# The wait for the relation weights moved to the first table, norms and tables two groups of columns further up

## The chip, the cores and the metric

The kernel runs on one core of one Trainium2 chip. The time is device microseconds for the whole kernel; the median of three runs before the change was 2759.0 us (2754.98 to 2760.86).

## The reference

Two graph layers over 6250 nodes of 256 features and 106,250 edges (self loops included), each with a residual and a layer norm:

```
y  = x @ w1                                    # layer 1
x1 = layernorm(x + relu(x @ w0 + segment_sum(y[src], dst)))
h_all = einsum('nf,rof->rno', x1, W)           # layer 2: 8 relations, 8 heads of 32
scores = leaky(h_all[etype, src] . attn_src + h_all[etype, dst] . attn_dst)
w  = exp(scores - amax[dst]); w = w / (segment_sum(w, dst) + 1e-12)
out = layernorm(x1 + segment_sum(h_all[etype, src] * w, dst))
```

## The kernel before

Everything is float32. The 6250 nodes make 25 buckets of 256 (two tiles of 128). The program is written per engine, with semaphores between the engines; each engine works through its own instructions strictly in the order in which they are written.

First (to about 250 us in the profile) `y = x @ w1` goes to DRAM (`y_d`), `x @ w0` stays on chip as the start of the sums, and the edges are sorted by bucket into 856 columns of 128 edges.

Then the stage that the change touches, called the column stage here. It runs over 214 groups of four columns (`NG`). For a group c:
- GpSimd gathers the 128 rows of `y_d` of each column, 4 indirect DMAs (L1303), into one of five buffers (`RING`); it waits for TensorE to be done with group c - 5.
- ScalarE makes the group's one-hot matrices (L1461, L1465).
- TensorE multiplies one-hots and rows (`sum_columns`, L1687): 8 calls, which the profile shows as 16 matmul instructions. It waits for the gathers, the one-hots and VectorE's sum before.
- VectorE adds the four PSUM results to the sums of the bucket (L777).

Between the groups stand other steps, each at a group number that every engine computes for itself. `done_at(t)` is the last group with columns of the t-th bucket in order of work; there is one such bucket about every nine groups, and the last two both end at group 213. The steps of bucket t, counted from `done_at(t)`: VectorE adds x and takes the statistics at +1 (`node_sums`, L786 to L796); GpSimd raises the variance to the power -0.5 at +7 (L1326); VectorE normalises at +8 (L805) and SP stores the result to `x1_d` (`keep_nodes`, L1209), whose queue also carries the loads of x and eight stores of 903 KB to `kl_d` (L1189); TensorE transposes at +9 (`turn_nodes`, L1726; the last bucket: +13) and ScalarE copies one group later (L1491); ten table units follow from +10 on (last bucket: +19), `9 * k // 10` groups apart. A unit (`table_unit`) multiplies a node tile by 512 columns of the relation weights W^T (L1737), or by the 128 columns of small score weights (L1740); ScalarE copies each out one group later (L1503, L1506, L1507). After the five units of a tile ScalarE issues its store of 1 MB to `ha_d` (L1512). The order of the loop ends with 25 rounds without columns (`LATE`).

The store buffer of a tile is `h_out` alone up to tile `LONE`, and ScalarE waits for the previous tile's store before the first copy of the next. Behind `LONE` three buffers take turns; two of them lie over the gather ring, so that they are free only after the last column. `LONE` is computed from the first bucket whose units all stand behind the last column.

W^T (2 MB) is loaded by SP (L1140) after nine loads of edge rows. TensorE waits for it (L1744) before the first column. TensorE also computes the small score weights right after group 1 (`small_weights`, L1697), which ScalarE copies before it makes the one-hots of group 2.

The second layer starts when the last store to `ha_d` has landed: GpSimd gathers rows of `ha_d` (L1348) in 55 batches.

Of the kernel before, what the change touches and what calls it, by code (L numbers as in the profile page):

```python
# [21 lines left out]
def graph_layers(nc, x, xT, src, dst, etype, w0, w1, W, WT, attn_src, attn_dst, out):  # L22
# [38 lines left out]
    BK = NT // 2  # L61
# [40 lines left out]
    with ExitStack() as ctx:  # L102
# [308 lines left out]

        def turn_at(t):

            return done_at(t) + (9 if t < BK - 1 else 13)

        LATE = 25
        assert all(done_at(t) < NG for t in range(BK)) and done_at(BK - 2) == NG - 1

        def unit_at(t, k):

            return done_at(t) + (10 if t < BK - 1 else 19) + 9 * k // 10

        def units_of(t):

# [3 lines left out]
        def _(v):  # L428
# [385 lines left out]
            for g in range(NG + LATE):  # L814
                if g < NG:
                    if g % 4 == 0:
                        some = min(16, COLS - 4 * g)
                        v.load(bucket_regs[0:some], bucket_row[0:1, 4 * g:4 * g + some])
                        bucket = [v.snap(r, min_val=0, max_val=BK - 1) for r in bucket_regs[0:some]]
                    add_columns(g, bucket[4 * (g % 4):4 * (g % 4) + 4])  # L820
                if g == AT["rows"]:
                    edge_rows()
                if g == AT["tiles"]:
                    step_tiles()
                if AT["tiles"] < g <= AT["tiles"] + BLK:
                    step_tiles_of(g - AT["tiles"] - 1)
                if g == AT["local"]:
                    step_places()
                if AT["turn"] < g <= AT["turn"] + 2 * BLK and (g - AT["turn"]) % 2 == 0:
                    turned_places((g - AT["turn"]) // 2 - 1)  # L830
                if g == AT["edges"]:
                    edge_features()
                if g == AT["borders"]:
                    borders()
                if g == AT["whole"]:
                    whole_steps()
                if g == AT["links"]:
                    link_rows()
                for t in range(BK):
                    if g == done_at(t) + 1:  # L840
                        node_sums(t, jobs[t])
                    if g == done_at(t) + 8:
                        normalise(t)


# [249 lines left out]
        def _(sp):  # L1095
# [117 lines left out]
            for c in range(NG + LATE):  # L1213
                if c == AT["rows"]:
                    store_rows()
                if c == AT["tiles"] + BLK:
                    store_step_tiles()
                if c == AT["edges"]:
                    last_edges()
                if c == AT["borders"]:  # L1220
                    first_steps()
                if c == AT["whole"]:
                    store_links()
                if AT["whole"] < c <= AT["whole"] + 2 * H and (c - AT["whole"]) % 2 == 0:
                    store_kl((c - AT["whole"]) // 2 - 1)
                if c == AT["links"]:
                    store_levels()
                for t in range(BK):
                    if c == max(0, done_at(t) - 8):
                        load_nodes(t)  # L1230
                    if c == done_at(t) + 8:
                        keep_nodes(t)
            sp.wait_ge(kl_kept, 16 * H)
            sp.wait_ge(near_kept, 16)
# [55 lines left out]
        @block.gpsimd  # L1290
        def _(g):
            g.iota(it_i, [[1, KR]], base=0, channel_multiplier=0).then_inc(iotas, 1)
            g.iota(pt_i, [[0, 1]], base=0, channel_multiplier=1).then_inc(iotas, 1)

            node_bound = g.snap(g.to_reg(NP_ - 1))
            row_bound = g.snap(g.to_reg((NP_ - P) * R - 1))

            def gather_columns(c):
                if c >= RING:
                    g.wait_ge(segs0, 4 * (c - RING) + 4)  # L1300
                for u in range(4):
                    k = 4 * c + u
                    g.indirect_dma_start(rows0[c % RING][:, u, :], None, y_d,  # L1303
                                         bass.IndirectOffsetOnAxis(ap=y_idx[:, k:k + 1], axis=0),
                                         bounds_check=node_bound, oob_is_err=True).then_inc(gath0[c % RING], 16)

            def gather_step_rows():
                g.wait_ge(setup, SU["tiles"])
                g.wait_ge(rows_stored, 16)
                for b in range(BLK):  # L1310
                    g.indirect_dma_start(step_f[:, b, :], None, edge_rows_d,
                                         bass.IndirectOffsetOnAxis(ap=i_i[:, b:b + 1], axis=0),
                                         bounds_check=KP - 1, oob_is_err=True).then_inc(step_rows, 16)

            g.wait_ge(goes_made, 1)
            g.tensor_tensor(jumps, jumps, wd[:, 1, :].unsqueeze(1).to_broadcast([P, WW, BK]), ALU.mult).then_inc(goes_made, 1)

            for h in range(2):
                g.wait_ge(y_stored[h], 16 * ((ITN + 1 - h) // 2))
            g.wait_ge(y_ready, 1)  # L1320
            def inverse_deviation(t):
                par = t % 2
                g.wait_ge(veps_made, t + 1)
                if t >= 2:
                    g.wait_ge(xn_made, 2 * t - 2)
                g.tensor_tensor(rstd[par][:, :], veps[par][:, :], minus_half[:, :], ALU.pow).then_inc(rstd_made, 1)  # L1326

            for c in range(NG + LATE):
                if c < NG:
                    if 4 * c <= OH < 4 * c + 4:  # L1330
                        g.wait_ge(y_ready, 2)
                    gather_columns(c)
                if c == AT["gather"]:
                    gather_step_rows()
                for t in range(BK):
                    if c == done_at(t) + 7:
                        inverse_deviation(t)

            g.wait_ge(h_stored, 16 * (NT - 1))
            ha_rows = ha_d.rearrange("n (r w) -> (n r) w", w=AW)  # L1340

            def gather(b, s):
                for q in range(4):
                    g.wait_ge(segs, B * b + 4 * q + 4)
                    g.sem_inc(pool_turns, 1)
                    for u in range(4):
                        k = 4 * q + u
                        g.indirect_dma_start(rows[s][:, k, :], None, ha_rows,  # L1348
                                             bass.IndirectOffsetOnAxis(ap=idx_t[:, B * b + k:B * b + k + 1], axis=0),
                                             bounds_check=row_bound, oob_is_err=True).then_inc(gath[s][q], 16)  # L1350

            g.wait_ge(begun, 1)
            for b in range(NB):
                gather(b, b % 4)


            def finish(it):
                n = it % 4
                g.wait_ge(aggr_made, 2 * (ITN + it) + 2)
                if it >= 4:  # L1360
                    g.wait_ge(fin_made, 2 * it - 6)
                g.tensor_scalar(veps_at[n], moments_at[n][:, :, 1], LN_EPS, None, ALU.add).then_inc(rstd_made, 1)  # L1362
                g.tensor_scalar(minus_mean[n], moments_at[n][:, :, 0], -1.0, None, ALU.mult).then_inc(rstd_made, 1)
                g.wait_ge(rstd_made, ITN + 4 * it + 1)
                g.tensor_tensor(rstd_at[n], veps_at[n], minus_half[:, :], ALU.pow).then_inc(rstd_made, 1)  # L1365
                g.wait_ge(rstd_made, ITN + 4 * it + 3)
                g.tensor_tensor(shift[n], minus_mean[n], rstd_at[n], ALU.mult).then_inc(rstd_made, 1)  # L1367

            for it in range(ITN):
                finish(it)  # L1370
# [225 lines left out]
        def _(t):  # L1596
# [133 lines left out]
            def table_unit(job, n, h, q):  # L1730
                par = job % 2
                t.wait_ge(xts_made, job + 1)
                if n >= 2:
                    t.wait_ge(unit_copied, n - 1)
                for c in range(DC):
                    if q < 4:
                        mm = t.matmul(ps[:, 4 + n % 2, :], lhsT=xts[par][:, h, c, :],  # L1737
                                      rhs=wT_sb[:, c, 512 * q:512 * q + 512], start=(c == 0), stop=(c == DC - 1))
                    else:
                        mm = t.matmul(ps[:, 4 + n % 2, 0:2 * RH], lhsT=xts[par][:, h, c, :], rhs=wab[:, c, :],  # L1740
                                      start=(c == 0), stop=(c == DC - 1))
                mm.then_inc(unit_made, 1)

            t.wait_ge(wT_in, 16)  # L1744
            unit = 0
            for c in range(NG + LATE):
                if c < NG:
# [138 lines left out]
```

## Time and profile before

| | us |
|---|---|
| median of three runs | 2759.0 |
| profiled execution | 2753.04 |
| its span | 2751.2 |

```profile
PE 2309.0 (84%) x9936; PEld 1645.4 (60%) x9936; DVE 1940.0 (71%) x4273; ACT 1637.1 (60%) x3465; POOL 1841.7 (67%) x1875
```

The line gives each engine's busy time, share of the span and instructions: PE is TensorE (PEld its weight loads), DVE VectorE, ACT ScalarE, POOL GpSimd; SP, which only issues DMAs, is not counted. TensorE looks busiest, but matmuls are pipelined and their ends modelled, and the share averages stages with different limits. A suffix q (SPq, ACTq) marks an instruction of the engine's queue. An idle time is given in brackets with what ended it; "issue" means that the engine waited for nothing that the profile shows.

### The profile page before, as it was taken

The numbers are of one execution on the slowest core, as the hardware profiler recorded it, in microseconds if no ns is written. First come the engines' busy times: TensorE is split into PE (matmuls) and PEld (weight loads), VectorE is DVE, ScalarE is ACT, GpSimd is POOL, SyncE is SP. The second block draws the span as 40 slices with busy tenths as digits, with TensorE's granted clock in tenths as the row PEclk, the third lists the DMA queues.
The fourth block names the chain that finished last, engine by engine and source line by source line (L and its number), as shares of the span: only waits on it lengthen the run. The fifth ranks groups of instructions, "written<-read, shape, count | busy, mean of one in ns | idle before, by whom it ended". The sixth has DMA issues, their size and how long they took to land. (4 is left out here: it accounts for less than half of the span.)

```text
span 2751.2 us, 38107 instructions
## 1 busy us (share of the span) xinstructions
PE 2309.0 (84%) x9936; PEld 1645.4 (60%) x9936; DVE 1940.0 (71%) x4273; ACT 1637.1 (60%) x3465; POOL 1841.7 (67%) x1875
## 2 busy tenths in 40 slices
PE   8796788999999999999987677777778878787775
PEld 3364666677777777777764555555555555555541
DVE  9895576555555555555552688888888888888887
ACT  4563455566666666666654566666666666666643
POOL 1002677777777777777762777777777777777735
PEclk9797899999999999999998698889888887889888
DMA  5202346764444444444464444554454445454535
GB/s 158 62 22 86 109 133 140 224 195 160 154 161 152 161 148 147 158 153 163 153 137 160 138 138 138 142 146 138 138 144 145 138 138 149 139 139 138 143 90 159
DMA packets 177777, 387.53 MB, mean 141 GB/s; under 512 B 42669, under 2 KB 106867, under 8 KB 171042
## 3 DMA queue, kind: packets, MB, share of 16 engines
q0 software_dynamic: 83888, 233.09, 30.4%
q1 hardware_dynamic: 86626, 99.05, 12.0%
q10 hardware_dynamic: 7056, 52.99, 4.9%
q8 instruction: 86, 1.41, 0.2%
q14 instruction: 121, 0.99, 0.1%
HBM read 302.96 MB, written 82.03 MB: 140 GB/s over the span
## 5 line engine op out<-in xcount | busy, mean ns | idle before, releaser
L1303 POOL DMA_INDIRECT region<-y_d,edge_z x856 | 875.2, 1022 | 472.1 <-issue 235.1
L1348 POOL DMA_INDIRECT region<-ha_d,idx_t x880 | 892.5, 1014 | 310.8 <-issue 228.9
L777 DVE TENSOR_TENSOR nodes<-ps,nodes 128x512 f32 x856 | 591.7, 691 | 501.8 <-PE ps L1687 384.7
L1687 PE MATMUL ps<-region 128*128 128x256 f32 x3424 | 795.0, 385 | 75.4 <-DMA region<-y_d,edge_z 22.9
L1687 PEld LDWEIGHTS ps<-region 128*128 128x128 f32 x3424 | 651.2, 193 | 250.6 <-issue 122.6
L1803 PE MATMUL ps<-region 128*128 128x264 f32 x1760 | 623.6, 485 | 160.0 <-DVE nodes L895 118.9
L1803 PEld LDWEIGHTS ps<-region 128*128 128x128 f32 x1760 | 350.9, 226 | 358.0 <-DVE nodes L895 239.4
L895 DVE TENSOR_TENSOR nodes<-ps,nodes 128x264 f32 x880 | 372.2, 423 | 54.2 <-DVE nodes L895 43.5
L1461 ACT ACTIVATE region<-iota_n,edge_z 128x256 f32<-128x256 f32 x856 | 364.7, 499 | 52.9 <-PE ps L1687 48.9
L1737 PE MATMUL ps<-region,edge_z 128*128 128x512 f32 x784 | 363.0, 592 | 4.0 <-ACT edge_z L1491 2.7
L1503 ACT COPY region<-ps 128x512 f32<-128x512 f32 x196 | 114.6, 586 | 341.6 <-PE ps L1737 290.8
L1786 PEld LDWEIGHTS ps<-edge_z,region 128*128 128x128 f32 x1760 | 258.5, 219 | 66.6 <-issue 51.6
L1556 ACT ACTIVATE region<-region,ones 128x512 f32<-128x512 f32 x220 | 158.8, 722 | 233.0 <-PE ps L1803 227.8
L1786 PE MATMUL ps<-edge_z,region 128*128 x1760 | 262.5, 300 | 28.9 <-issue 19.1
L1549 ACT ACTIVATE region<-iota_row,local_t 128x128 f32<-128x128 f32 x880 | 277.6, 386 | 0.0
L884 DVE TENSOR_TENSOR region<-region,ps 128x1024 f32<-128x1024 f32 x220 | 265.1, 1205 | 0.0
L1465 ACT ACTIVATE region<-region,ones 128x1024 f32<-128x1024 f32 x214 | 246.0, 1150 | 7.0
L1737 PEld LDWEIGHTS ps<-region,edge_z 128*128 128x128 f32 x784 | 146.9, 189 | 125.3 <-issue 114.0
L1542 ACT ACTIVATE region<-region,part 128x512 f32<-128x512 bf16 x220 | 155.4, 706 | 22.8 <-PE ps L1786 14.9
L1545 ACT ACTIVATE region<-region,ones 128x512 f32<-128x512 f32 x220 | 158.8, 722 | 7.1
L938 DVE TENSOR_TENSOR region<-region 128x128 f32<-128x128 f32 x55 | 16.1, 293 | 156.4 <-DMA region<-ha_d,idx_t 156.4
L1820 PE MATMUL ps<-ident,region 128*128 128x128 f32 x55 | 25.1, 457 | 93.7 <-DVE region L940 93.7
(265 smaller groups left out, 1857.6 us busy)
## 6 DMA issues: line engine op xcount, KB each, us to landing
ha_d<-region ACTq DMA_DIRECT2D x49, 1056.0 KB
region<-near_d SPq DMA_DIRECT2D x55, 512.0 KB, 5.4
region<-ha_d,idx_t POOLq DMA_INDIRECT x880, 2.9
region<-y_d,edge_z POOLq DMA_INDIRECT x856, 2.9
edge_z<-level_d SPq DMA_DIRECT2D x55, 136.0 KB, 3.7
kl_d<-region SPq DMA_DIRECT2D x8, 903.0 KB
edge_z<-kl_d SPq DMA_DIRECT2D x55, 129.0 KB, 2.7
y_d<-edge_z SPq DMA_DIRECT2D x25, 256.0 KB, 3.2
```

Source lines behind the costliest of these rows:

```text
L777: v.tensor_tensor(into, ps[:, u, :], into, ALU.add).then_inc(added0, 1)
L884: v.tensor_tensor(rows[s][:, 4 * q:4 * q + 4, 0:D].rearrange("p u (h d) -> p u h d", h=H), rows[s][:, 4 * q:4 * q + 4, 0:D].rearrange("p u ...
L895: v.tensor_tensor(acc[:, ds(tile * AW, AW)], ps[:, u, 0:AW], acc[:, ds(tile * AW, AW)], ALU.add).then_inc(added, 1)
L1303: g.indirect_dma_start(rows0[c % RING][:, u, :], None, y_d, bass.IndirectOffsetOnAxis(ap=y_idx[:, k:k + 1], axis=0), bounds_check=node_bou ...
L1348: g.indirect_dma_start(rows[s][:, k, :], None, ha_rows, bass.IndirectOffsetOnAxis(ap=idx_t[:, B * b + k:B * b + k + 1], axis=0), bounds_ch ...
L1461: last = a.activation(sel0[c % SEL][:, u, :], iota_n[:, :], ACT.Abs, bias=y_local[:, 4 * c + u:4 * c + u + 1], scale=-1.0)
L1465: a.activation(sel0[c % SEL].rearrange("p u n -> p (u n)"), sel0[c % SEL].rearrange("p u n -> p (u n)"), ACT.Relu, bias=ones[:, 0:1], scal ...
L1549: last = a.activation(apart[q % 2][:, u, :], iota_row[:, :], ACT.Abs, bias=local_t[:, ds(B * b + 4 * q + u, 1)], scale=-1.0)
L1687: mm = t.matmul(ps[:, u, h * D:(h + 1) * D], lhsT=sel0[c % SEL][:, u, h * P:(h + 1) * P], rhs=rows0[c % RING][:, u, :], start=True, stop=True)
L1737: mm = t.matmul(ps[:, 4 + n % 2, :], lhsT=xts[par][:, h, c, :], rhs=wT_sb[:, c, 512 * q:512 * q + 512], start=(c == 0), stop=(c == DC - 1))
L1786: mm = t.matmul(ps[:, 5 + q // 2, at_col:at_col + RH], lhsT=st[q][:, u, :], rhs=b_sb[:, ds(tile[u] * RH, RH)], start=True, stop=True)
L1803: t.matmul(ps[:, u, 0:AW], lhsT=sel[q][:, u, :], rhs=rows[b % 4][:, 4 * q + u, :], start=True, stop=True).then_inc(segs, 1)
```

## The change

All group numbers from the norm on move up by two (GpSimd's power by one, the last bucket's transposes by four, its units by three), the units' spacing goes from `9 * k // 10` to `8 * k // 10`, and the wait for W^T goes from ahead of the loop into the first table unit. `LONE` follows from `unit_at` and goes from 43 to 45.

```diff
         def turn_at(t):
-            return done_at(t) + (9 if t < BK - 1 else 13)
+            return done_at(t) + (7 if t < BK - 1 else 9)
...
         def unit_at(t, k):
-            return done_at(t) + (10 if t < BK - 1 else 19) + 9 * k // 10
+            return done_at(t) + (8 if t < BK - 1 else 16) + 8 * k // 10
...
-                    if g == done_at(t) + 8:
+                    if g == done_at(t) + 6:
                         normalise(t)
...
-                    if c == done_at(t) + 8:
+                    if c == done_at(t) + 6:
                         keep_nodes(t)
...
-                    if c == done_at(t) + 7:
+                    if c == done_at(t) + 6:
                         inverse_deviation(t)
...
             def table_unit(job, n, h, q):
                 par = job % 2
                 t.wait_ge(xts_made, job + 1)
+                if n == 0:
+                    t.wait_ge(wT_in, 16)
...
-            t.wait_ge(wT_in, 16)
             unit = 0
             for c in range(NG + LATE):
```

## Rows read from the trace of the kernel before

**Rows 1.** The page: costliest groups (count, busy us, mean ns), DMA issues (median landing).
```profile
L1303 POOL DMA_INDIRECT region<-y_d,edge_z x856 | 875.2, 1022 | 472.1 <-issue 235.1
...
region<-y_d,edge_z POOLq DMA_INDIRECT x856, 2.9
```

**Rows 2.** View of L1303, whole span: idle before it until (us, times).
```profile
  issue: 235.1, 777
...
  PE ps L1687: 40.2, 78
```

**Rows 3.** Timeline of 225 to 345 us: start, length, engine, line [idle before].
```profile
250.81 1.29 POOL L1303 DMA_INDIRECT region<-y_d,edge_z x1 [196.83 <-DVE edge_z L661]
...
269.96 9.68 PE L1687 MATMUL ps<-region 128*128 128x256 f32 x32 [21.07 <-DMA region<-WT_in]
...
279.47 2.75 PE L1697 MATMUL ps<-nodes,edge_z 128*128 128x16 f32 x24
...
291.29 12.72 PE L1687 MATMUL ps<-region 128*128 128x256 f32 x48 [3.46 <-issue]
...
297.35 1.01 POOL L1303 DMA_INDIRECT region<-y_d,edge_z  x1 [9.74 <-PE ps L1687]
...
318.26 1.01 POOL L1303 DMA_INDIRECT region<-y_d,edge_z  x1 [5.13 <-PE ps L1687]
```

**Rows 4.** View of L1303 from 560 to 1428 us: idle until.
```profile
  PE ps L1687: 15.8, 54
```

**Rows 5.** Timeline of a steady stretch, 700 to 712 us.
```profile
703.37 0.34 ACTq L1512 DMA_DIRECT2D ha_d<-region  x1
...
706.03 1.88 PE L1737 MATMUL ps<-region,edge_z 128*128 128x512 f32 x4
...
707.75 3.63 PE L1687 MATMUL ps<-region 128*128 128x256 f32 x16
...
708.26 0.59 ACT L1503 COPY region<-ps 128x512 f32<-128x512 f32 x1 [1.62 <-DMA ha_d<-region]
...
711.21 1.88 PE L1737 MATMUL ps<-region,edge_z 128*128 128x512 f32 x4
```

**Rows 6.** DMA view: gather queue from 250.8 to 266 and to 268 us; W^T.
```profile
q0 software_dynamic: 373, 1.03, 20.3%
...
q0 software_dynamic: 530, 1.46, 25.2%
...
region<-WT_in SPq DMA_DIRECT2D x1, 2048.0 KB, 12.3
```

**Rows 7.** Windows: length, busy us of PE, PEld, DVE, ACT, POOL; granted clock, DMA share, GB/s.
```profile
270.00:276.00 6.00, 6.00 (x16) 4.83 (x17) 1.94 (x3) 0.00 (x0) 4.56 (x5) 0.58 0.38 117
560.00:1400.00 840.00, 825.59 (x3333) 612.30 (x3332) 485.35 (x780) 544.83 (x1028) 650.95 (x644) 1.00 0.48 157
```

**Rows 8.** Timeline at the first bucket's variance.
```profile
344.37 0.42 DVE L796 TENSOR_SCALAR veps<-moments 128x2 f32<-128x2 f32 x1
```

**Rows 9.** Timeline of the last columns and what follows, 1430 to 1484 us.
```profile
1430.55 3.33 PEld L1687 LDWEIGHTS ps<-region 128*128 128x128 f32 x16 [2.03 <-DMA region<-y_d,edge_z]
...
1435.99 3.33 PEld L1687 LDWEIGHTS ps<-region 128*128 128x128 f32 x16 [0.82 <-DMA region<-y_d,edge_z]
...
1440.01 0.60 PE L1726 MATMUL ps<-ident,edge_z 128*128 128x128 f32 x4
...
1442.09 7.14 PE L1737 MATMUL ps<-region,edge_z 128*128 128x512 f32 x16 [1.48 <-ACT edge_z L1491]
...
1445.78 0.74 DVE L805 TENSOR_SCALAR edge_z<-edge_z,moments,rstd 128x256 f32<-128x256 f32 x2 [0.26 <-POOL rstd L1326]
...
1457.39 0.60 PE L1726 MATMUL ps<-ident,edge_z 128*128 128x128 f32 x4
...
1482.98 0.35 ACTq L1512 DMA_DIRECT2D ha_d<-region  x1
```

**Rows 10.** View of L1503, ScalarE's copy of a table unit: idle until.
```profile
  DMA ha_d<-region: 50.8, 20
```

## Prediction

> **What bounds the kernel now.** I read the page's costliest groups first, then the line of the first layer's gathers (who made GpSimd wait), then the timeline of three places: the start of the columns, a steady stretch, and the end.
>
> In the page the first layer's 856 gathers take 1022 ns each on GpSimd and their landing a median of 2.9 us [rows 1]. The gather's own view splits the idle time before them: 777 times nothing but issue (235.1 us, 0.30 each), and 78 times TensorE, 40.2 us [rows 2]. A gather thus costs about 1.32 us and a group of four 5.26. Of the 40.2 us, 78 x 0.30 = 23.4 is the same issue time; only 16.8 us are true waits for a free buffer of the ring. Two of them make up most: 9.74 and 5.13 us, at 297.35 and 318.26 us [rows 3]. From 560 us on the TensorE share is 15.8 us in 54 times, 0.29 each: none is a true wait [rows 4]. So from about 560 us to the last column the stage runs at GpSimd's own pace. TensorE needs less: 16 matmuls of a group take 3.46 us (707.75 to 711.21), a 512-column table unit 1.72 (706.03 to 707.75) [rows 5]. Over a table's nine groups that is 9 x 3.46 + 8 x 1.72 and about 1.3 for the two small units and the transposes, 46.2 us, against 9 x 5.26 = 47.3 on GpSimd, its power operation not counted.
>
> Two ends therefore matter: whatever lets GpSimd skip a ring wait early moves the whole stage, and whatever follows the last column moves the start of the second layer. The middle is worth nothing unless it makes GpSimd wait.
>
> **The wait for W^T at the start.** TensorE stands at its wait until 269.96 although gathers started at 250.81 [rows 3]; the load took 12.3 us [rows 6]. The 32 matmuls of groups 0 and 1 then take 9.68 us, the second 16 about 3.63 of it, so group 1 starts at 276.0. The small weights follow (279.47), ScalarE copies them and only then makes the one-hots of group 2, which TensorE starts at 291.29. Its end frees the buffer that GpSimd waits for at 297.35 [rows 3]. That chain hangs on group 1's start alone.
>
> Without the wait group 0 starts when its rows are there. A group is 4 x 128 KiB, two are 1.05 MB. The gather queue has moved 1.03 MB by 266 us and 1.46 MB by 268, beside the edge rows and W^T [rows 6]. I take 268.0 for group 1 and, from the same pace, 261 for group 0. Group 0 runs at the low clock: the first stretch after the wait shows a granted 0.58, mostly the 1.2 GHz level [rows 7], and 9.68 - 3.63 = 6.05 us for 16 matmuls, so it ends at 267.1, ahead of group 1's rows. Group 1: 276.0 - 268.0 = **8.0 us** earlier, and with it 291.29, 297.35 and 318.26. GpSimd would reach the first of these waits free of the ring at 297.35 - 9.44 = 287.9, the buffer is free at 289.35: it still waits 1.4 us, so all 8.0 pass on, there and at the wait of 318.26, whose 4.8 us stay. Bounds: group 1 as slow as group 0 did at half clock costs 2.4 more (5.6 us gained); a landing of 2.9 us, the page's median, would put it behind a half-clock group 0 that starts at 258, at 264 (12.0 gained; the two waits hold 14.3). Between 5.6 and 12.0 I stay at 8.0, since the bytes are of this very stretch.
>
> A rule to weigh here, of the Trainium skill, DMA: Bandwidth & Descriptors, "Issuing engines are not separate DMA queues": transfers started by different engines end up on the same 16 DMA engines and interleave. It speaks against the full gain, because the gathers share with the load that TensorE no longer waits for. By the rule the 8.0 holds, without it the 12.0; the bytes per queue agree with the rule.
>
> The wait reappears in the first table unit, now in group 16. W^T has landed some 90 us before. All of TensorE's queue stands behind it, but it costs nothing; it would cost only if that load had not landed by 360 us.
>
> **Norms and tables two groups up.** Per table these move: two normalising operations on VectorE, one 256 KB store on SP, one power operation on GpSimd (by one group only), four transposes, one ScalarE copy, ten units with their copies and two 1 MB stores on ScalarE's queue. Nothing is added. What each could wait for:
> - GpSimd's power operation waits for VectorE's variance at the group after the table's last. The first table is tightest: variance written at 344.37 + 0.42 = 344.8 [rows 8]; in the new place GpSimd reaches it after group 14's gathers, about 345.1 in this trace's time. 0.3 us of margin, and both ends move together. Later GpSimd is at most five groups ahead; then VectorE needs two sums (0.9 us each) and some 2 us of statistics after the buffer's release, 3.8 us, against 5.26 for the four gathers. 0 us, with at most 1 us for the first table.
> - SP's node store passes two groups up, ahead of one of the first layer's eight kl stores and behind the others; the stores come in bursts either way. 0, give or take the below.
> - The unit pattern 9k//10 had one double group per table, 8k//10 has two, and a gap of two groups instead of one before the next table. A double group is 3.46 + 3.44 = 6.9 us on TensorE, 1.6 over GpSimd's 5.26; the sparse groups beside it give it back (3.9). ScalarE waits for its output buffer once per table instead of up to twice. That touches GpSimd only where it is ring-bound, before 560 us, whose remaining true waits are some 2 us. I take 0, bounds -2 and +2.
>
> **The tail.** Before, all ten units of table 22 come after the last column. TensorE takes group 213 at 1435.99, straight behind its rows' landing, ends 3.73 later, transposes table 22 (1440.01), waits for the copy, starts its units at 1442.09 and transposes table 23 at 1457.39 [rows 9]. The norms of tables 23 and 24 are ready at 1446.5 (1445.78 + 0.74), so they are not the bound.
> After, transposes and units 0 and 1 of table 22 stand ahead of group 213. Group 212 starts at 1430.55: 1430.55 + 3.46 + 3.44 = 1437.45, so group 213 starts 1.46 late and ends at 1440.9. Six large and two small units are left: 6 x 1.72 + 2 x 0.43 = 11.2, to 1452.1. But the bound LONE goes from tile 43 to 45: tile 45 now shares one output buffer with tile 44 and must wait for its store. In the steady stretch the copy behind a store comes 4.89 us after its issue (703.37 to 708.26) [rows 5]. On TensorE the third unit of tile 45 needs the first one copied: store about 1 after the small unit, 4.89 to the copy, 0.59 for it, 6.5, against 3.9 unhindered: 2.7 us of stall. Transposes of table 23: 1454.8 instead of 1457.39, **2.6 us**. From there to the last store (1482.98) the order is as before. Bounds: no stall, 5.3; a store as long as twice the usual, -2.3.
>
> **Sum.** -8.0 - 2.6 + 0 = -10.6 us against the profiled execution: 2753.04 (span 2751.2) goes to 2742.4. The median of the runs, 2759.0, is 6 above that; the difference applies to it: 2748.4, I say **2748.5**.
>
> **Rivals.**
> 1. Only the start pays (18%): the tail's store waits eat the 2.6 us, or the doubles delay group 213. For it: ScalarE waited for such stores 20 times before, 2.5 us each [rows 10]. 2759.0 - 8.0 = 2751.
> 2. More comes through (22%): group 1 nearer 264, the ring waits of 500 to 560 us gone with the wider gap between tables, less stall in the tail. 9.5 + 2 + 4 = 15.5: 2743.5.
> 3. The change doesn't move GpSimd (8%): the ring is held by something that does not shift, such as VectorE's edge preparation behind the 318.26 wait. Only the tail is left: 2756.5. Against: VectorE there follows TensorE's group 3.
> 4. Slower (4%): the sparse groups (one small unit, then only transposes) leave TensorE idle so long that its clock falls to 1.2 GHz in each table; then the stage turns TensorE-bound. It has 47.3 - 46.2 = 1.1 us to spare per table; it decides from 1.1 + 10.6/24 = 1.5 us lost per table. At 3 us lost, 24 x 1.9 - 10.6 = +35: 2794. Against: the idle left is 1.4 us per group, and groups with one small unit are there now, at a granted 1.00 from 560 to 1400 us [rows 7].
> 5. The forecast (48%).
>
> Whatever moves under 0.2% (5.5 us) can't be told from no change here. Faster: 48 + 18 + 22, less what scatter takes, 0.84; same 0.12; slower 0.04. The range reaches from rival 2 with a little scatter to rival 3: 2741 to 2756.
>
> **What would show it.** TensorE's first columns near 261 and group 2 near 283; true ring waits of GpSimd of about 9 us in all instead of 16.8; last first-layer gather near 1419; table 23's transposes about 20 us after it lands minus 2.6; the second layer's first gather some 10 us earlier; its own stage unchanged. Wrong if GpSimd shows a wait at the power operation in many tables, if granted clock leaves 1.0 in the middle, or if group 2 starts after 288.

## The result, and the profile after

The changed kernel takes 2751.92 us in the median of 8 runs (2748.38 to 2754.81), the kernel before 2759.32 (2754.98 to 2761.88, also 8). The ratio is 0.9974 with a 95% interval of 0.9963 to 0.9985: 7.2 us less, where 10.6 were forecast. The profiled execution of before (2753.04) was faster than all eight of its runs and that of after (2753.87) one of its slower ones, so the two spans say nothing of the gain; each stage is compared from its own first gather, and with a second trace of either kernel where it matters (the repeats among the experiments).

The page of the changed kernel, its span and the costliest group, against [rows 1]:

```profile
span 2752.1 us, 38106 instructions
L1303 POOL DMA_INDIRECT region<-y_d,edge_z x856 | 877.6, 1025 | 468.8 <-issue 242.5
```

Its view of L1303 over the whole span (idle before it until: us, times), against [rows 2]:

```profile
  issue: 242.5, 803
  PE ps L1687: 30.0, 52
```

Before, 78 waits were put down to TensorE with 40.2 us; now 52 with 30.0. Less 0.30 of issue each, the true waits fell from 16.8 to 14.4 us. The forecast was 9. So the stage behind the first layer's gathers was moved by the start, and something took most of that away again.

The timeline of the start (start, length, engine, line, [idle before, what ended it]), against [rows 3]:

```profile
260.85 5.38 PE L1687 MATMUL ps<-region 128*128 128x256 f32 x16 [12.36 <-DMA region<-y_d,edge_z]
266.81 3.73 PE L1687 MATMUL ps<-region 128*128 128x256 f32 x16 [0.58 <-DMA region<-y_d,edge_z]
270.37 2.75 PE L1697 MATMUL ps<-nodes,edge_z 128*128 128x16 f32 x24
283.73 12.81 PE L1687 MATMUL ps<-region 128*128 128x256 f32 x48 [3.46 <-issue]
```

TensorE no longer waits for W^T: it starts group 0 as its rows land (260.85, not 269.96), group 1 at 266.81 instead of 276.0, and group 2 at 283.73 instead of 291.29. That is 9.2 us at group 1, of which 7.6 reach group 2.

GpSimd's gathers in the same trace, those that waited longest for TensorE:

```profile
289.89 1.01 POOL L1303 DMA_INDIRECT region<-y_d,edge_z  x1 [2.65 <-PE ps L1687]
...
310.72 1.01 POOL L1303 DMA_INDIRECT region<-y_d,edge_z  x1 [5.06 <-PE ps L1687]
...
477.20 1.02 POOL L1303 DMA_INDIRECT region<-y_d,edge_z  x1 [3.21 <-PE ps L1687]
...
518.80 1.01 POOL L1303 DMA_INDIRECT region<-y_d,edge_z  x1 [3.14 <-PE ps L1687]
```

The wait of 9.74 us at 297.35 has become 2.65, that of 5.13 stays at 5.06: the start's gain is on GpSimd, 7.1 us at group 18, counted from each kernel's first gather. It is 6.6 at group 30. Then two waits that the kernel before did not have, at groups 38 and 45, cost 2.9 and 2.8 us, and at group 60 only 0.7 us of the gain are left. Two of before's own waits (groups 47 and 52, 0.4 and 1.6 us) are gone, which is in that sum. In this trace the last gather of the layer is issued at 1426.0, before at 1426.8; counted from each kernel's first gather, that is 0.4 us earlier.

### The profile page after: what moved, and what is told of

The parts are those of the page before. It is cut to its first block and busy times, and to the rows that moved or that the text cites. A ratio compares the mean times of both kernels' runs of the same rounds, so it can differ in the third digit from the quotient of the medians.

```text
span 2752.1 us, 38106 instructions
## 1 busy us (share of the span) xinstructions
PE 2301.1 (84%) x9936; PEld 1642.0 (60%) x9936; DVE 1938.4 (70%) x4273; ACT 1639.6 (60%) x3465; POOL 1846.5 (67%) x1875
## 5 line engine op out<-in xcount | busy, mean ns | idle before, releaser
L1303 POOL DMA_INDIRECT region<-y_d,edge_z x856 | 877.6, 1025 | 468.8 <-issue 242.5
L1503 ACT COPY region<-ps 128x512 f32<-128x512 f32 x196 | 114.7, 587 | 342.1 <-PE ps L1739 302.4
L1542 ACT ACTIVATE region<-region,part 128x512 f32<-128x512 bf16 x220 | 155.4, 706 | 22.9 <-PE ps L1787 14.9
```

What stands on the lines that cost most here:

```text
L1303: g.indirect_dma_start(rows0[c % RING][:, u, :], None, y_d, bass.IndirectOffsetOnAxis(ap=y_idx[:, k:k + 1], axis=0), bounds_check=node_bou ...
```

## Experiments

**1. The two halves apart.** The wait alone:

```diff
@@ table_unit
                 t.wait_ge(xts_made, job + 1)
+                if n == 0:
+                    t.wait_ge(wT_in, 16)
@@ ahead of the column loop
-            t.wait_ge(wT_in, 16)
```

> Only the wait for W^T moves into the first table unit; norms and tables stay as before. Theory A (the start's 7.5 us are kept unless table units fall into the stretch of slow gathers): group 2 starts near 283.7, GpSimd's lead of 7.5 us over before is still 6 to 8 us at the last gather (issued near 1419), the tail is as before, time -6 to -9 us against before. Theory B (the slow gathers around 430 to 500 us hold the ring at fixed places whatever the tables do): GpSimd's lead falls to 0 to 2 us by group 60 here too, time 0 to -3 us.

The other half alone, all of the diff's other edits with the wait left ahead of the columns:

```diff
-            return done_at(t) + (9 if t < BK - 1 else 13)
+            return done_at(t) + (7 if t < BK - 1 else 9)
-            return done_at(t) + (10 if t < BK - 1 else 19) + 9 * k // 10
+            return done_at(t) + (8 if t < BK - 1 else 16) + 8 * k // 10
...
```

> Only norms and tables move up; TensorE still waits for W^T ahead of the columns. Theory A: new ring waits of GpSimd at groups 38 to 45, 3 to 6 us in all, of which 1 to 2 us come back at groups 47 and 52; the last columns some 3 us later, the tail 1 to 4 us shorter; time -2 to +4 us against before. Theory B: no new ring waits, the tail alone shows: -1 to -4 us.

And both kernels as they are, on the same chip:

> The changed kernel once more, for a second trace. If what the first trace shows at groups 38 to 45 (ring waits of 3.2 and 3.1 us, GpSimd's lead down from 7.5 to 1 or 2 us) belongs to the schedule, it is there again at the same groups. If it was chance, the lead is 4 us or more at group 60. Time -6 to -9 us against before.

> The kernel before once more, as a control: time within 0.1% of before; its second trace shows how far the second layer's length and the last columns scatter between two executions of one program. I expect the second layer to differ by up to 4 us and the last gather's issue by up to 3 us.

Measured against one set of runs of before (2757.87): wait only 2746.40, ratio 0.9966 (0.9953 to 0.9979); tables only 2762.86, 1.0020 (1.0010 to 1.0029); the changed kernel again 2749.99, 0.9974 (0.9965 to 0.9983); before again 2757.96, 1.0005 (0.9996 to 1.0014). The last says what such a comparison can tell from nothing: two sets of runs of one kernel came out 0.0005 apart (1.4 us), with an interval of 0.0009 to either side.

So the wait alone makes all of the gain, and theory A of its expectation holds. Moving the tables up without the wait's change costs 0.2%, as theory A says there. On top of the wait's change the ratios differ by 0.08% the same way, but their intervals overlap, so the times do not show that cost; the traces show where it arises. In the trace of tables only GpSimd meets the same two waits, where W^T is still waited for as before:

```profile
485.41 1.03 POOL L1303 DMA_INDIRECT region<-y_d,edge_z  x1 [3.24 <-PE ps L1687]
...
526.86 1.01 POOL L1303 DMA_INDIRECT region<-y_d,edge_z  x1 [2.92 <-PE ps L1687]
```

Since the start of the columns is unchanged there, the waits at groups 38 and 45 belong to the tables' new place and not to the earlier start. The second trace of the changed kernel has both too (3.0 and 3.0 us).

The second trace of the kernel before shows how far its start scatters:

```profile
268.97 9.90 PE L1687 MATMUL ps<-region 128*128 128x256 f32 x32 [20.45 <-DMA region<-WT_in]
...
299.86 1.01 POOL L1303 DMA_INDIRECT region<-y_d,edge_z  x1 [12.58 <-PE ps L1687]
```

TensorE starts 1.0 us earlier than in [rows 3] and GpSimd's first wait is still 2.8 longer. Between TensorE's start and that wait lie the 64 small matmuls for the small weights, from L1697's first to ScalarE's first copy behind them: 8.4 us in the first trace (279.47 to 287.87), 11.3 in this one, 9.9 and 9.6 in the two of the changed kernel, 10.1 and 9.9 in the two of wait only. The mean granted clock of that stretch was 0.85 in the first trace and 0.62 in this one.

This matters for every comparison with one trace. The table gives when GpSimd issues the first gather of a group, in us behind its very first one (read from the timelines of L1303):

| trace | group 18 | group 30 | group 60 | last gather |
|---|---|---|---|---|
| before | 112.1 | 185.8 | 350.1 | 1175.9 |
| before again | 115.2 | 188.8 | 356.3 | 1182.7 |
| tables only | 115.3 | 189.4 | 359.2 | 1187.1 |
| changed | 105.0 | 179.1 | 349.3 | 1175.6 |
| changed again | 105.3 | 179.3 | 349.6 | 1175.8 |
| wait only | 106.9 | 180.7 | 347.2 | 1173.7 |
| wait only again (experiment 4) | 105.1 | 178.7 | 343.4 | 1169.5 |

The first trace of before is ahead of its second by 3.1 us at group 18 and by 6.8 at the last gather (the expectation allowed 3); of what is added between, 2.4 us are the wait at group 47, 0.4 us in the first trace and 2.9 in the second. The second layer differs by 0.5 us only.

**2. Which of the table edits makes the waits.** The changed kernel with before's spacing of the units inside a table:

```diff
-            return done_at(t) + (8 if t < BK - 1 else 16) + 8 * k // 10
+            return done_at(t) + (8 if t < BK - 1 else 16) + 9 * k // 10
```

> The changed kernel with the units' spacing back at 9k//10: the wait and the two groups stay moved, the second double group per table goes. If the shift by two groups makes the new ring waits at groups 38 and 45 (table work pulled ahead of groups 33 to 40, where TensorE has no slack), they are still there, 4 to 6 us together, and the time is -6 to -8 us against before. If the double groups make them, they fall under 1.5 us together and the time is -9 to -12 us.

The kernel before with the wait moved and the new spacing only, tables and norms in their old place:

```diff
-            return done_at(t) + (10 if t < BK - 1 else 19) + 9 * k // 10
+            return done_at(t) + (10 if t < BK - 1 else 19) + 8 * k // 10
```

> Only the wait moved, plus the spacing 8k//10 at the old place of norms and tables. If the shift is to blame: as with the wait alone, -8 to -10 us, ring waits at 38 and 45 under 1.5 us together. If the double groups are: ring waits of 4 us and more between groups 36 and 55 beyond the wait alone's, -4 to -7 us.

The changed kernel with the first six tables at the old place, then one and two groups up:

```diff
+        def off(t):
+            return 10 if t < 6 else 9 if t < 8 else 8
...
-            return done_at(t) + (8 if t < BK - 1 else 16) + 8 * k // 10
+            return done_at(t) + (off(t) if t < BK - 1 else 16) + (9 if t < 5 else 8) * k // 10
```

> The wait moved; norms and tables stand as before up to the fifth bucket, go to 8k//10 and nine groups at the sixth to eighth, and stand as in the changed kernel from the ninth bucket on (group 79). If the loss lies in the place (groups 29 to 45) alone, GpSimd's gain of the start stays as with the wait alone (ring waits at 38 and 45 gone) and the shorter tail comes on top: -10 to -13 us. If the moved tables cost anywhere in the stage, -6 to -8 us.

Measured against before at 2757.41: old spacing in the new place 2748.36, 0.9969 (0.9957 to 0.9981); new spacing in the old place 2747.85, 0.9962 (0.9948 to 0.9976); first tables late 2747.88, 0.9960 (0.9947 to 0.9974). The times of the three are within 0.5 us and cannot be ranked; the traces can. True waits of GpSimd behind group 30, by group: changed kernel 38, 45 and two small ones, 6.5 us; old spacing in the new place 45 (2.0) and two small ones, 2.7 us, the one at 38 gone; first tables late 47 and 52, as before, 38 and 45 gone; new spacing in the old place none at all. Of the last, the view of L1303 from 400 to 600 us:

```profile
  PE ps L1687: 2.5, 9
```

Nine times 0.28 us, all of it issue. So neither edit makes both waits alone: the wait at 38 needs the earlier place and the denser pattern together, the one at 45 comes with the earlier place, and the new spacing by itself is a gain in waits (those at 47 and 52, 2.4 to 4.0 us with the wait moved, disappear). Of the expectations, that of the spacing alone holds in its first branch; old spacing in the new place fits neither (2.0 us of waits at the two groups), and first tables late fits its first branch in the waits and, by the ratio (11.0 us), in the time. In time none of the three can be told from wait only. And the new spacing in the old place loses some of its waits' gain again: from group 60 to 213 its gathers need 824.2 us, against 822.1 to 822.5 with wait only. Why was not tried.

What makes the wait at 45 is to be seen in ScalarE and TensorE. In the changed kernel:

```profile
510.88 1.07 ACT L1503 COPY region<-ps 128x512 f32<-128x512 f32 x2 [7.79 <-DMA ha_d<-region]
...
514.83 3.70 PE L1687 MATMUL ps<-region 128*128 128x256 f32 x16 [1.26 <-issue]
```

In the kernel before:

```profile
520.02 0.59 ACT L1503 COPY region<-ps 128x512 f32<-128x512 f32 x1 [7.79 <-DMA ha_d<-region]
```

ScalarE stands 7.79 us for the store of the shared output buffer, and its copy comes ahead of the next group's one-hots, so TensorE gets that group late: group 40 in the changed kernel (514.83), group 42 in the kernel before (523.49). The buffers of these two groups are the ones that GpSimd wants for groups 45 and 47. So the wait at 45 is before's wait at 47, two groups up with the tables, and a price that the prediction left out: it named this buffer in the middle, but put a wait for its store into the sum only at the tail.

**3. Does W^T's load still hold the start?** Wait moved, and SP issues the load only behind its stores of the edge rows, at AT["rows"], instead of ahead of its loop:

```diff
-            sp.dma_start(wT_sb, WT.rearrange("(c p) n -> p c n", p=P)).then_inc(wT_in, 16)
@@ behind store_rows()
+                    sp.dma_start(wT_sb, WT.rearrange("(c p) n -> p c n", p=P)).then_inc(wT_in, 16)
```

> The wait alone moved, and SP issues the load of W^T only behind the store of the edge rows (near 300 us) instead of at 257. If W^T's bytes delay the gathers of group 1, TensorE starts it 3 to 4 us earlier than with the wait alone (near 263 to 264 instead of 267), GpSimd's ring wait at group 7 goes and the time is another 1 to 3 us shorter: -10 to -13 us against before. If the edge rows delay them, group 1 starts within 1 us of the wait alone and the time is the same as there, -8 to -10 us.

2745.91 against 2757.41: 0.9962 (0.9948 to 0.9976). Its start, timeline:

```profile
260.67 8.74 PE L1687 MATMUL ps<-region 128*128 128x256 f32 x32 [12.55 <-DMA region<-y_d,edge_z]
```

Group 0 begins 10.6 us behind the first gather, against 10.4 in the changed kernel and in wait only. Group 1 now follows straight on it, 15.7 us behind the first gather, against 16.4 and 16.7, and group 2 comes at 31.9, against 33.3 and 33.8. The two combined kernels of experiment 4, with the same later load, have group 1 at 15.9 and 16.0 and group 2 at 31.9 and 32.0. All seven traces with the wait moved and the load in its old place are later: group 1 at 16.4 to 19.2, group 2 at 33.1 to 34.7. So the load still holds the start, by 1.1 to 2.8 us at group 2: less than the 3 to 4 us at group 1 of the expectation's first branch, whose time (-10 to -13 us) came true, and more than nothing. In time this kernel cannot be told from wait only (0.9962 and 0.9966).

**4. Together.** New spacing in the old place with the later load, then the same with the first tables' lateness and the changed kernel's place for the rest, and wait only once more:

> The wait moved, W^T loaded behind the store of the edge rows, spacing 8k//10 at the old place of norms and tables. If the parts add: no ring wait behind group 18 (as with the spacing alone) and the start of the later load, -11 to -14 us against before. If the start and the ring waits give the same microseconds twice, -9 to -11 us, as each of them alone.

> As e9, and norms and tables one group up from the seventh bucket on and two from the ninth on, with the changed kernel's last tables. If the moved tables shorten the tail by 1 to 3 us and cost nothing from group 79 on: 1 to 3 us below e9, last gather to table 23's transposes 27 to 30 us instead of 30.6. If they cost in the middle, the last gather comes 1 us or more later than in e9 and the time is the same or worse.

> The wait alone once more, beside the two combinations on one chip: -8 to -10.5 us against before. Its ring waits behind group 20 are again those at groups 47 and 52, 2 to 4 us together; none at 38.

On a second chip, before at 2755.65: spacing and load 2743.34, 0.9950 (0.9936 to 0.9963); all three 2739.82 (2738.45 to 2744.51), 0.9947 (0.9933 to 0.9960); wait only 2747.66, 0.9969 (0.9957 to 0.9980). Wait only repeats its 0.9966 of the first chip, with its waits at 47 and 52 (2.4 us together) as expected. Spacing and load is in the range of the first branch of its expectation (13.8 us by the ratio), but its interval and those of the two parts overlap, so that the parts add is not shown. All three together came out as said: last gather to table 23's transposes 28.1 us. The third kernel, with the spacing 8 * k // 10 for every table, is the fastest of the study, by medians 15.8 us below before; that it beats the one without the late shift is not settled, since their intervals nearly coincide. Its true waits (those of a group's first gather, less 0.30 each) add up to 6.9 us, the lowest, against 17.4 and 23.0 in the two traces of before and 14.8 and 15.3 in those of the changed kernel. All of it is at groups 10 and 18.

## Why the prediction was right, and where it was not

**The start: right, with two errors that offset each other.** Group 0 came at 260.85 (said: 261) and group 1 at 266.81, 1.2 us ahead of the 268.0 that was said. The prediction's own row had the bytes of two groups (1.05 MB) moved at about 266 and not at 268, so 268.0 was too late. What reached group 2 reached GpSimd too, as worked out: it still waits 2.4 us net at the first of the two places, so nothing was lost to the free ring. The other error: the prediction took the chain from group 1 to group 2 as rigid. It is not: the small weights between them ran 1.5 us longer here (9.9 against 8.4) at a lower granted clock, and so 9.2 became 7.6. It also took one trace of before as typical; its second trace runs the same stretch in 11.3 and has group 2 at 293.4, against which the start's gain is 9.7. The trace of tables only, with the wait in its old place, agrees with the second: GpSimd reaches group 18 at 115.3. So 8.0 is near the 7.1 of the one trace that it was worked out from, and some 2 us less than the other two show. The bounds of 5.6 and 12.0 held all.

The prediction weighed a rule of the Trainium skill, "DMA: Bandwidth & Descriptors", section "Issuing engines are not separate DMA queues": transfers started by different engines interleave on the same 16 DMA engines. The traces agree with it as far as they reach: with the load gone from that stretch group 1 is no longer held by its rows, and group 2 comes 1.1 to 2.8 us earlier. But that is less than the 4 us that lay between the 8.0 and the 12.0. Without the load it is group 0 itself, 5.3 to 5.5 us long, that holds group 1.

**The tables' new place: the step that failed.** The prediction said of the middle "I take 0, bounds -2 and +2", on the ground that true ring waits before 560 us were some 2 us in all and that a double group's 1.6 us is given back by the sparse groups. Measured: between groups 30 and 60 GpSimd needs 5.9 us more than in the first trace of before. Of these 4.5 are true waits (6.5 against 2.0) and 1.1 longer gathers; the small rest is one power operation more, which now falls inside the stretch and is missing behind it. Against the second trace of before, whose own waits are 4.5 us there, it is 2.7 us more; tables only, 5.4 and 2.2. So every pair is beyond the bound of +2, and the term that failed is this 0. The timeline of TensorE in the changed kernel, groups 29 (439.51), 32 (460.31) and 33 (470.63) and the units behind 29:

```profile
439.51 6.50 PE L1687 MATMUL ps<-region 128*128 128x256 f32 x16 [5.47 <-DMA region<-y_d,edge_z]
...
446.18 3.60 PE L1739 MATMUL ps<-region,edge_z 128*128 128x512 f32 x8
...
460.31 3.62 PE L1687 MATMUL ps<-region 128*128 128x256 f32 x16
...
470.63 6.29 PE L1687 MATMUL ps<-region 128*128 128x256 f32 x16 [6.26 <-DVE nodes L777]
```

The same three groups with the wait moved only:

```profile
439.23 3.62 PE L1687 MATMUL ps<-region 128*128 128x256 f32 x16
...
454.15 3.62 PE L1687 MATMUL ps<-region 128*128 128x256 f32 x16
...
462.96 5.38 PE L1687 MATMUL ps<-region 128*128 128x256 f32 x16 [3.46 <-ACT region L1465]
```

Both begin group 29 at the same time of their traces, as this trace of wait only had its late rows one group earlier, at group 28. Up to group 32 the changed kernel needs 20.8 us, the other 14.9: 2.9 more for group 29 itself (6.50 against 3.62), and 3.0 for four large units between them in place of two large and a small one. From 32 to 33 it needs 10.3 against 8.8. In both, VectorE does a step of its own here that comes once, the edge borders (L731 to L744), and only then adds group 32, so TensorE has nowhere to put group 33. The 1.5 us between them lie behind the borders, in front of VectorE's first add of group 32, in the changed kernel and with the wait moved only:

```profile
469.79 0.69 DVE L777 TENSOR_TENSOR nodes<-ps,nodes 128x512 f32 x1 [3.69 <-issue]
...
462.12 0.69 DVE L777 TENSOR_TENSOR nodes<-ps,nodes 128x512 f32 x1 [2.16 <-issue]
```

Here VectorE loads the bucket numbers of sixteen columns into registers, as at every fourth group. The trace's record of that load is 2.62 us long in the changed kernel and 1.10 in the other. It is 2.6 to 2.7 in the three traces that have both the tables' new place and the new spacing, and 1.10 in all ten others; why is open. The changed kernel ends group 33 at 476.92, the other at 468.34. It is the buffer of group 33 that GpSimd needs for group 38, in a ring of five. With the wait moved only it arrives 5.1 us after the buffer is free, before 5.4; with the tables moved too it would start at 474.3 and waits 2.9.

So the slack of TensorE over GpSimd was some 5 us in that place, and late rows, two slow groups, the denser units and VectorE's longer load together used 8. The late rows alone do not do it. In old spacing in the new place group 29 waits 6.20 us for its rows, takes 6.31, and starts later still, counted from the first gather (190.4, against 189.1 in the changed kernel); yet group 38 does not wait there. From group 29 to 32 that kernel needs 18.9 us instead of 20.8 and from 32 to 33 again 8.8, and its group 33 is fast:

```profile
470.18 3.75 PE L1687 MATMUL ps<-region 128*128 128x256 f32 x16 [3.46 <-ACT region L1465]
```

The prediction read a wait of 0 as cover without asking how large, and took its durations (3.46, 1.72, rows landed in 2.9) from the steady stretch behind 560 us, though the kernel before shows the gaps in this one as well (groups 29 and 33 stood 4.19 and 3.50 us idle and took over 5 us each).

What stands beside the late rows of group 29: SP stores single elements just then. The DMA view of the changed kernel from 428 to 438 us (queue: packets, MB, share of 16 engines), behind SP's stores of last_d at 427.00 and 427.30:

```profile
q0 software_dynamic: 81, 0.24, 64.9%
q1 hardware_dynamic: 912, 0.00, 4.1%
```

The gather queue (q0) moves 0.24 MB in these 10 us, and its 81 packets take 64.9% of the engines' time, 1.3 us each; from 410 to 420 it moves 1.18 MB in 432 packets of 0.14 us (36.5%). With the wait moved only the stores are issued at 422.07 and 422.37 and hit group 28 instead. That the one causes the other was seen side by side and was not tried.

**The tail: half right.** The timeline of the changed kernel, against [rows 9]:

```profile
1429.21 6.58 PE L1687 MATMUL ps<-region 128*128 128x256 f32 x16 [4.69 <-DMA region<-y_d,edge_z]
...
1439.07 3.62 PE L1687 MATMUL ps<-region 128*128 128x256 f32 x16
...
1451.28 1.07 ACT L1503 COPY region<-ps 128x512 f32<-128x512 f32 x2 [4.24 <-DMA ha_d<-region]
1452.01 3.67 PE L1739 MATMUL ps<-region,edge_z 128*128 128x512 f32 x8 [1.44 <-ACT region L1503]
...
1455.97 0.60 PE L1726 MATMUL ps<-ident,edge_z 128*128 128x128 f32 x4
```

The stall for the shared output buffer is there as named: ScalarE waits 4.24 us for the store of ha_d, TensorE 1.44 of them (said: 2.7). The units do stand ahead of group 213. But that group starts at 1439.07, 3.1 us later than before (said: 1.5): group 212, though it began 1.3 us earlier than before, waited 4.69 us for rows and then took 6.58 us where 3.46 were reckoned. So table 23's transposes come at 1455.97, 1.4 us earlier than before, of which 0.8 are the earlier last gather: the tail itself paid 0.6. In the second trace, with 212 at 3.73 us, they come 27.2 us behind the last gather instead of 30.6 to 30.9 in before: 3.4 to 3.7. The forecast of 2.6 lies between the two. Windows of the changed kernel (length; busy us of PE, PEld, DVE, ACT, POOL; granted clock, DMA share, GB/s), against [rows 7]:

```profile
527.00:1425.00 898.00, 880.31 (x3547) 653.63 (x3545) 515.33 (x833) 582.92 (x1094) 696.35 (x688) 1.00 0.50 161
1429.00:1436.00 7.00, 6.79 (x17) 5.36 (x18) 2.13 (x4) 0.00 (x0) 0.00 (x0) 0.57 0.79 85
```

**The sum.** By ratios the wait alone brings 0.34% and, on the second chip, 0.31% (9.4 and 8.5 us), about what the start gives GpSimd: 7.1 us against the first trace of before, 9.9 with the two repeats. The tables' new place costs 0.20% by itself (5.5 us) and 0.08% on top of the wait (2.2 us, inside the noise). The two halves don't seem to add, as 9.4 less 5.5 would leave 3.9 and 7.2 came out, but with intervals of 0.1% and more this is not settled. Against the forecast of 10.6, 3.4 us are missing in the runs. The middle's loss is what stands against them: 5.9 us against the first trace of before, 2.7 with the two repeats, where 0 was said. It would weigh more if the start were not worth more in the repeats than the 8.0 of the sum. That the time still came within 3.4 us of the forecast was in part luck: a missing cost and a gain put too low stand against each other. One pair of traces shows how little it proves alone. The spans of the first pair say 0.9 us slower, those of the repeats 8.0 faster.

**The rivals.** Rival 1 (only the start pays, 2751) has the nearest time, 0.9 us off, but the wrong mechanism: the tail's gain was not eaten by store waits at the tail; the middle lost time, by rows, units and store waits in another place. Rival 2's wait from 500 to 560 us did go with the new spacing, but others came in front of it. Rival 3 falls, GpSimd moved by 7.1 us at group 18. Rival 4 falls: the granted clock is 1.00 from 527 to 1425 us. The power operation waited only twice, behind the last gather (19.8 us together), as it did before (16.0). "Last first-layer gather near 1419" was reached by no trace of the changed kernel (1426.0, 1426.6); wait only has 1421.7 and 1420.6.

**Left open.** Whether the slow rows behind the single-element stores are caused by them; and how much of the difference between traces in the second layer (1262.6 to 1267.3 us from its first gather to the end, over all kernels) is chance. That stage holds no edit, and it scatters by more than the tail's whole term; it is 1.3 to 2.2 us longer in both traces of the changed kernel than in both of before, which two against two cannot settle. Open too: why VectorE's register load before group 33 is longer with both table edits, and why the new spacing in the old place lengthens the gathers behind group 60.

## What to carry to other kernels

When the engine that sets the pace is made earlier, look at the engines behind it in the stretch where they already have gaps: a wait of zero says only that the slack is not negative, so measure how large it is (when the buffer came free against when it was asked for) before you count a gain as passed on. Take durations for a step from the stretch in which it will stand, not from the steady part. And when a change has two halves, run them apart: here the half that moved work to an earlier place cost time by itself instead of giving 2.6 us, while the new spacing alone, in the old place, took two waits away, though its time cannot be told from that of the wait alone.

## What the runs showed of the hardware

- A gather queue beside 912 packets of single elements moved 0.24 MB in 10 us in packets of 1.3 us, against 1.18 MB in packets of 0.14 us in 10 us just ahead. That the one causes the other is not shown.
- The same 64 small matmuls took 8.4, 9.9 and 11.3 us in traces of two kernels, with mean granted clocks of 0.85, 0.71 and 0.62 over the stretch; this alone moves the start by up to 2.9 us between two traces of one kernel.
- What a stall costs TensorE behind it is not fixed by its length. Over all 13 traces, from group 8 on, a group's sixteen matmuls took 3.7 to 3.8 us in 87 of 92 cases after 1.0 to 2.2 us idle (the others up to 5.4). After 3.2 to 4.2 us they did so in 8 of 41, and the others took up to 6.8. After 4.3 to 6.3 us all 20 took 5.3 to 6.7. The granted clock was 0.56 to 0.58 for three of the slowest (439 to 446, 470 to 477 and 1429 to 1436 us of the changed kernel), near the 1.2 GHz level.
- VectorE's load of sixteen numbers into registers took 1.10 us in most of the 54 cases of a trace and up to 4.4 in some.
- The last groups' rows land late in both kernels' traces. From 1424 to 1436 us of before the gather queue had the DMA engines almost to itself, and its 332 packets took 90.6% of their time, 0.52 us each, against 0.15 from 700 to 712. In the changed kernel a store to ha_d moved beside it (1.08 MB). The reason was not tried.
